# Decoder layer on eight cores: the end of self-attention and the work around the first norm in another order

## The chip, the cores and the metric

One Trainium2 chip, eight cores. Each core runs the same program on one of eight batch elements; the cores exchange nothing. The time is device microseconds from start to end of the slowest core, lower is better. Within a core TensorE (PE, with its weight loads PEld), VectorE (DVE), ScalarE (ACT), GpSimd (POOL) and the DMA queues (SP issues nearly all of them) run side by side, each in its own fixed order, and meet at semaphores.

## The reference, cut to what matters

T = 128 rows of x per core, width 512, context of 128 rows. Three blocks, each with a residual and a norm:

```python
x = layernorm(x + self_attn(x))        # 32 heads of 16, 8 key/value heads, rope, causal, softmax, @ Wo
x = layernorm(x + cross_attn(x, ctx))  # 32 heads of 128, 4 key/value heads, keys and values of [ctx, x], @ Wo
x = layernorm(x + ffn(x))              # x @ base.T + bias, plus two of eight low-rank experts
```

The cross-attention's four weights are large: Wq 512x4096, Wk and Wv 512x512, Wo 4096x512, all float32.

## The kernel before

Everything is written out by hand, an instruction list for each engine with explicit semaphores; there is no scheduler, so the order in the code is the order on the engine.

**Self-attention** works in eight waves (one for each key/value head, four query heads in each). For a wave, PE makes the scores in a PSUM bank (banks 2 to 5, wave w in bank 2 + w % 4), DVE takes the negated maximum, ACT the exponentials (`exponentials`), PE transposes the four probability blocks into bank 0 or 1 (`transpose_probs`), and ACT or, for waves 1, 3 and 5, DVE copies them to SBUF (`probs_copy`, tile `pt`). Two waves make a chunk c of 128 columns: `weigh_values(c)` makes the sums of the probabilities (`SUM`) and the weighted values (`AT`), DVE divides one by the other (`attn_normalized`, tile `attn_t`), and `project_out(c)` adds the chunk's product with `wo` to bank 7 (`WO_ACC`). `SUM` is one place, bank 6, for all four chunks; `AT` is bank 6 for chunks 0 and 1 and bank 2 for 2 and 3. So `weigh_values(c)` waits until chunk c - 1 is normalized (`at_copied`). The queries are made in two halves; `queries_scaled(half)` on ACT brings the transposed queries from PSUM to `qt`, with the scale.

**First norm.** `layer_norm(0, WO_ACC, x1_ready)` on DVE with `deviation(0)` on ACT gives x1; `transpose_x1` on PE, then `rows_high` (ACT) and `rows_low` (DVE) split the transposed x1 in a high and a low float32r part, `xth` and `xtl`.

**Cross-attention** multiplies float32 as three float32r products (low x high, high x low, high x high). Its weights come as a stream of blocks of 1 MB, each four pieces of 128x512: block 0 is Wk, 1 Wv, 2, 3, 5, 7 ... 15 are eight query blocks, the others eight output blocks. SP loads a block into one of four raw buffers once the low halves of the block four before are made. ACT makes the high half of a piece (`weights_high`, in the order of the stream, `wh`; POOL does blocks 0 and 1), POOL the low half (`wl`, L343) and counts it in `w_split`, and PE waits for that count. `project_keys(0)` and `project_values(0)` make keys and values of the context, which need nothing of self-attention but free banks; `project_keys(1)`, `project_values(1)` and `project_queries` need the split x1. Each of these is twelve products of 128x512. Then a loop over 16 units of two heads makes scores, softmax, transposes, values and output, and the next queries among them. `bring_table` loads an activation table on ACT ahead of its use (square root before the norm, exponential before the cross softmax).

The body of PE's list between the last transposes and the first cross scores, before:

```python
transpose_probs(6); weigh_values(2); project_out(1); transpose_probs(7); weigh_values(3); project_out(2); project_out(3)
project_keys(0, (0, 1, 2)); transpose_x1(); project_keys(0, (3,)); project_values(0, (0,)); project_keys(1)
transpose_keys(0); project_values(0, (1, 2, 3)); project_queries(0); transpose_keys(1); project_values(1, (0,))
```

Of the kernel before, what the change touches and what calls it, by code (L numbers as in the profile page):

```python
# [20 lines left out]
ALU = mybir.AluOpType  # L21
# [6 lines left out]
C = D // P  # L28
# [49 lines left out]
def decoder(nc, x, xt_in, context, sa_wq, sa_wkv, sa_wo, stream, lora, base_b, table, out):  # L78
    with ExitStack() as ctx:
# [127 lines left out]


        QB, KVB, QTB, KTB = bank[0], bank[1], (bank[1], bank[6]), bank[6]
        SC, SUM, WO_ACC = bank[2:6], bank[6][:, 0:T], bank[7]  # L210
        KB, VB, KXB, X1B = (bank[4], bank[0]), bank[1], bank[2], (bank[3], bank[5])
        XS, XPT, XO, XQT, XQ, XY = bank[0:2], bank[2:4], bank[4], bank[5], bank[6], bank[7]
        WARM_START, WARM_NORM = 6, 6
# [2 lines left out]
        def PT(w):  # L216

            return bank[1] if w % 2 == 0 else bank[0]

        def AT(c):  # L220

            return bank[6][:, T:2 * T] if c < 2 else bank[2][:, 0:T]

        DVE_WAVES = (1, 3, 5)
        ACT_WAVES = [w for w in range(NS) if w not in DVE_WAVES]
# [140 lines left out]
        def _(pe):  # L366
# [91 lines left out]
            def transpose_probs(w):  # L458
                pe.wait_ge(exp_done, w + 1)
                if w == 0:  # L460

                    pe.wait_ge(qt_copied, 1)
                elif w == 1:

                    pe.wait_ge(roped_q, 2)
                else:
                    pe.wait_ge(*PT_COPIED(w - 2))
                transpose_blocks(PT(w), [probs[:, w % 2, j, :] for j in range(GS)]).then_inc(pt_ready, 1)

            def by_quadrant(o, c, stationary):  # L470


                for e in range(2):
                    for quad in range(4):
                        w, i = 2 * c + quad // 2, 2 * (quad % 2) + e
                        mm = pe.matmul(o[quad * QUAD:(quad + 1) * QUAD, 0:T], stationary(w, (1 - e) * HD),  # L476
                                       pt[:, w % 4, i, :], start=(e == 0), stop=(e == 1), skip_group_check=True)
                return mm

            def weigh_values(c):  # L480

                for w in (2 * c, 2 * c + 1):
                    pe.wait_ge(*PT_COPIED(w))
                if c == 0:

                    pe.wait_ge(qt_copied, 2)
                    pe.wait_ge(made, 11)
                else:
                    pe.wait_ge(at_copied, c)
                if c == 2:  # L490

                    pe.wait_ge(exp_done, 5)
                by_quadrant(SUM, c, lambda w, o: onepad[:, o:o + QUAD]).then_inc(sum_ready, 1)
                by_quadrant(AT(c), c, lambda w, o: vpad[:, w, o:o + QUAD]).then_inc(at_ready, 1)

            def project_out(c):
# [141 lines left out]
            transpose_probs(5)  # L638
            project_out(0)
            transpose_probs(6)  # L640
            weigh_values(2)
            project_out(1)
            transpose_probs(7)
            weigh_values(3)
            project_out(2)
            project_out(3)

            project_keys(0, (0, 1, 2))
            transpose_x1()
            project_keys(0, (3,))  # L650
            project_values(0, (0,))
            project_keys(1)
            transpose_keys(0)
            project_values(0, (1, 2, 3))
            project_queries(0)
            transpose_keys(1)
            project_values(1, (0,))
# [60 lines left out]
        def _(act):  # L718
# [59 lines left out]
            def keys_copy(src):  # L778
                act.wait_ge(k_done, src + 1)
                if src == 1:  # L780
                    act.wait_ge(kx_ready, 1)
                copy(kraw[:], KB[src][:]).then_inc(k_copied, 1)
# [59 lines left out]
            exponentials(0)  # L842
            exponentials(1)
            probs_copy(0)
            queries_scaled(1)
            exponentials(2)
            exponentials(3)
            probs_copy(2)
# [5 lines left out]
            probs_copy(6)  # L854
            probs_copy(7)
            bring_table(ACT.Sqrt)
            weights_high(3)
            deviation(0)
            weights_high(1)
            rows_high(X1B, x1t_ready, x1_hi)  # L860
            keys_copy(0)
            bring_table(ACT.Exp)
            weights_high(4)
            keys_high(0)
            keys_copy(1)
            weights_high(2)
            values_high(0)
            weights_high(6)
            queries_copy(0)
            keys_high(1)  # L870
            queries_high(0)
            values_high(1)
            weights_high(1)
            cross_exp(0)
            weights_high(2)
            queries_copy(1)
# [37 lines left out]
        def _(dve):  # L914
# [30 lines left out]
            def rope_q(half):  # L945
# [4 lines left out]
                dve.tensor_tensor(qrot[:, half].rearrange("p (j r n) -> p r j n", j=2, r=NS // 2), r1, r2, ALU.add)\  # L950
                    .then_inc(roped_q, 1)

            def probs_copy(g):
                dve.wait_ge(pt_ready, g + 1)
                if g >= 4:

                    dve.wait_ge(at_ready, g // 2 - 1)
                dve.tensor_copy(pt[:, g % 4], chunked(PT(g))).then_inc(pt_copied_dve, 1)
# [8 lines left out]
            def attn_normalized(c):  # L967
                dve.wait_ge(sum_ready, c + 1)
                if c < 2:

                    dve.wait_ge(at_ready, c + 1)
                link(dve.reciprocal(share_of[:, c % 2, :], SUM))
                dve.wait_ge(at_ready, c + 1)
                dve.tensor_tensor(attn_t[:, c, :], AT(c), share_of[:, c % 2, :], ALU.mult).then_inc(at_copied, 1)

# [105 lines left out]
            negated_maximum(2)  # L1081
            rope_q(1)
            negated_maximum(3)
            probs_copy(1)
            negated_maximum(4)
            negated_maximum(5)
# [10 lines left out]


            rows_low(X1B, x1_hi, x1_split)
            keys_low(0)  # L1100
            values_low(0)
            keys_low(1)
            queries_low(0)
            cross_max(0)
# [99 lines left out]
```

## Time and profile before

| | |
|---|---|
| three timed runs | 150.64 us in the middle (149.59 to 150.77) |
| the profiled execution | 149.43 us |
| its span, slowest core (core 5) | 147.6 us; the eight cores 143.4 to 147.6 |
| PE busy | 132.9 us (90%) |
| POOL busy | 106.2 us (72%) |
| ACT busy | 94.4 us (64%) |
| DVE busy | 85.7 us (58%) |
| DMA | 24.06 MB, mean 163 GB/s |

All times below are microseconds from the start of the span on core 5, unless another core is named. A busy share tells little here: PE's share is high because products are pipelined and their modelled ends overlap, so what counts is from the start of one to the start of the next. The chain of waits says what set the end; idle time that a row shows in brackets is that of the engine just before it, with what ended it.

### The profile page before, as it was taken

The numbers are of one execution on the slowest core, as the hardware profiler recorded it, in microseconds if no ns is written. First come the engines' busy times: TensorE is split into PE (matmuls) and PEld (weight loads), VectorE is DVE, ScalarE is ACT, GpSimd is POOL, SyncE is SP. The second block draws the span as 40 slices with busy tenths as digits, with TensorE's granted clock in tenths as the row PEclk, the third lists the DMA queues.
The fourth block names the chain that finished last, engine by engine and source line by source line (L and its number), as shares of the span: only waits on it lengthen the run. The fifth ranks groups of instructions, "written<-read, shape, count | busy, mean of one in ns | idle before, by whom it ended". The sixth has DMA issues, their size and how long they took to land.

```text
span 147.6 us, 2480 instructions; the slowest of 8 cores (143.4 to 147.6 us)
## 1 busy us (share of the span) xinstructions
PE 132.9 (90%) x838; PEld 104.6 (71%) x838; DVE 85.7 (58%) x202; ACT 94.4 (64%) x229; POOL 106.2 (72%) x109
## 2 busy tenths in 40 slices
PE   7765978998899989999999999999999999899960
PEld 2454756664578868989988998899979977664730
DVE  0023464874631136687768667776676698736742
ACT  4002259767479958999798789887986344433351
POOL 6004999920938999999999999999999999400000
PEclk9999599999999999999999999999999999999996
DMA  5899999936035076448655855584564000000002
GB/s 138 140 288 337 294 295 342 353 131 251 4 67 222 13 271 240 138 195 284 186 149 238 284 182 155 233 282 151 169 257 147 7 0 0 0 0 0 4 0 71
DMA packets 4770, 24.06 MB, mean 163 GB/s; under 512 B 659, under 2 KB 915, under 8 KB 2326
## 3 DMA queue, kind: packets, MB, share of 16 engines
q1 hardware_dynamic: 4614, 23.77, 49.0%
q8 instruction: 7, 0.11, 0.3%
q10 hardware_dynamic: 144, 0.13, 0.3%
q14 instruction: 5, 0.04, 0.1%
HBM read 23.64 MB, written 0.26 MB: 162 GB/s over the span
## 4 chain that ended last, share of the span: by engine, by line
PE 69%; DVE 11%; ACT 9%; DMA 5%; issue 2%; SPq 1%; ACTq 0%
PE bank L378 44%; PE bank L369 11%; DMA wq<-in_wq 5%; ACT wh L722 4%; PE bank L412 3%; PE bank L453 3%; PE bank L476 3%; PE bank L500 3%; DVE stats L981 2%; ACT L824 1%; DVE qrot L950 1%; ACT kraw L722 1%; DVE xol L924 1%; PE bank L705 1%; PE bank L442 1%
## 5 line engine op out<-in xcount | busy, mean ns | idle before, releaser
L343 POOL TENSOR_TENSOR wl<-raw,wh 128x512 fp32r<-128x512 f32 x72 | 90.2, 1284 | 10.2 <-ACT wh L722 9.6
L722 ACT ACTIVATE wh<-raw 128x512 fp32r<-128x512 f32 x64 | 35.4, 634 | 0.0
L722 ACT ACTIVATE xpth<-bank 128x512 fp32r<-128x512 f32 x16 | 9.6, 600 | 14.3 <-PE bank L369 14.2
L378 PE MATMUL bank<-wh,xtl 128*128 128x512 f32 x40 | 17.0, 425 | 0.0
L378 PE MATMUL bank<-wh,xth 128*128 128x512 f32 x40 | 15.8, 394 | 0.0
L378 PE MATMUL bank<-wl,xth 128*128 128x512 f32 x40 | 15.7, 394 | 0.0
L809 ACT ACTIVATE bank<-bank,xmax 128x256 f32<-128x256 f32 x32 | 14.3, 449 | 0.3 <-DVE xmax L1048 0.3
L1057 DVE TENSOR_SCALAR xp<-bank,xsum 128x256 f32<-128x256 f32 x32 | 14.0, 480 | 0.6
L378 PE MATMUL bank<-wh,xol 128*128 128x512 f32 x32 | 13.0, 406 | 0.3
L1048 DVE TENSOR_REDUCE xmax<-bank 128x2 f32<-128x512 f32 x16 | 11.0, 686 | 3.8 <-PE bank L378 3.8
L1069 DVE CAST xoh<-bank 128x256 fp32r<-128x256 f32 x16 | 6.8, 422 | 10.5 <-PE bank L378 10.5
L924 DVE TENSOR_TENSOR xptl<-bank,xpth 128x512 fp32r<-128x512 f32 x16 | 11.0, 688 | 3.1 <-ACT xpth L722 3.0
L378 PE MATMUL bank<-wl,xoh 128*128 128x512 f32 x32 | 12.5, 391 | 0.0
L378 PE MATMUL bank<-wh,xoh 128*128 128x512 f32 x32 | 12.5, 391 | 0.0
L756 ACT ACTIVATE probs<-bank,smax 128x128 f32<-128x128 f32 x32 | 8.9, 390 | 2.9 <-DVE smax L964 2.9
L369 PE MATMUL bank<-ident,xp 128*128 128x128 f32 x64 | 9.7, 274 | 0.3 <-DVE xp L1057 0.3
L378 PE MATMUL bank<-kh,xql 128*128 128x256 f32 x32 | 9.5, 297 | 0.0
L378 PE MATMUL bank<-xpth,vl 128*128 128x256 f32 x32 | 9.2, 289 | 0.1
L378 PE MATMUL bank<-kh,xqh 128*128 128x256 f32 x32 | 9.1, 283 | 0.0
L378 PE MATMUL bank<-xpth,vh 128*128 128x256 f32 x32 | 9.0, 283 | 0.0
L378 PE MATMUL bank<-xptl,vh 128*128 128x256 f32 x32 | 9.0, 283 | 0.0
L378 PE MATMUL bank<-kl,xqh 128*128 128x256 f32 x32 | 9.0, 282 | 0.0
(151 smaller groups left out, 281.8 us busy)
## 6 DMA issues: line engine op xcount, KB each, us to landing
raw<-in_stream SPq DMA_DIRECT2D x18, 1024.0 KB, 5.4
wq<-in_wq SPq DMA_DIRECT2D x4, 256.0 KB, 8.0
raw<-in_stream SPq DMA_DIRECT2D x2, 512.0 KB, 9.1
wo<-in_wo SPq DMA_DIRECT2D x1, 1024.0 KB, 15.9
raw<-in_lora SPq DMA_DIRECT2D x1, 528.0 KB, 3.5
wkv<-in_wkv SPq DMA_DIRECT2D x2, 256.0 KB, 5.0
xt<-in_xt SPq DMA_DIRECT2D x1, 256.0 KB, 3.0
cx_raw<-in_context SPq DMA_DIRECT2D x1, 256.0 KB, 8.5
```

Source lines behind the costliest of these rows:

```text
L343: pool.tensor_tensor(piece(wl, n, j), piece(raw, n, j), piece(wh, n, j).bitcast(F32), ALU.subtract).then_inc(w_split, 1)
L369: last = pe.transpose(dst[:, j * P:(j + 1) * P], s, ident[:])
L378: mm = pe.matmul(o, l, r, start=(first and i == 0), stop=(last and i == len(ops) - 1), skip_group_check=True)
L412: mm = pe.matmul(QB[:, HALVES[a]], xt[:, c, :], wq[:, a, c, :], start=(c == 0), stop=(c == C - 1), skip_group_check=True)
L453: mm = pe.matmul(SC[r][:, 2 * j * T:2 * (j + 1) * T], qt[rows, 2 * half + j, :], kt[rows, half, :], start=False, stop=(j == 1), skip_group ...
L722: return act.activation(o, i, ACT.Copy, scale=scale)
L756: last = act.activation(probs[:, g % 2, i, :], SC[g % len(SC)][:, i * T:(i + 1) * T], ACT.Exp, bias=smax[:, g % len(SC), i:i + 1])
L809: last = act.activation(s, s, ACT.Exp, bias=xmax[:, u % 2, j:j + 1], accum_out=xsum[:, u % 2, 0, j:j + 1])
L924: return dve.tensor_tensor(o, whole, high.bitcast(F32), ALU.subtract)
L1048: dve.tensor_reduce(xmax[:, u % 2, :], XS[u % 2][:, :].rearrange("p (j k) -> p j k", j=2), AX_X, ALU.max, negate=True).then_inc(xmax_set, 1)
L1057: last = dve.tensor_scalar(xp[:, u % 2, j, :], XS[u % 2][:, j * KEYS:(j + 1) * KEYS], xsum[:, u % 2, 1, j:j + 1], None, ALU.mult)
L1069: link(dve.tensor_copy(xoh[:, u % 2], XO[:, 0:2 * T]))
```

## The change

Five things are reordered. Nothing is computed differently.

1. On PE the transposes of wave 7 go ahead of `weigh_values(2)`, `weigh_values(3)` follows at once, and `project_out(1)`, `(2)`, `(3)` stand in a row.
2. Chunk 3 has banks of its own, `SUM` in bank 3 and `AT` in bank 5. It no longer waits for the normalization of chunk 2, but for all eight exponentials.
3. Behind the projections all of `project_keys(0)` and the first chunk of `project_values(0)` stand ahead of `transpose_x1`, and the other three chunks of `project_values(0)` right behind it, ahead of `project_keys(1)`.
4. ACT's `weights_high` are spread anew (17 pieces before the first cross exponential, as before), and `values_high(0)` comes earlier, with the exponential table behind it. DVE's `values_low(0)` goes ahead of `keys_low(0)`.
5. `queries_scaled(1)` moves from ACT to DVE.

```diff
-        SC, SUM, WO_ACC = bank[2:6], bank[6][:, 0:T], bank[7]
+        SC, WO_ACC = bank[2:6], bank[7]
...
+        def SUM(c):
+
+            return (bank[6] if c < C - 1 else bank[3])[:, 0:T]
+
         def AT(c):
 
-            return bank[6][:, T:2 * T] if c < 2 else bank[2][:, 0:T]
+            return bank[6][:, T:2 * T] if c < 2 else bank[2][:, 0:T] if c == 2 else bank[5][:, 0:T]
...
-                else:
+                elif c < C - 1:
                     pe.wait_ge(at_copied, c)
                 if c == 2:
 
                     pe.wait_ge(exp_done, 5)
-                by_quadrant(SUM, c, lambda w, o: onepad[:, o:o + QUAD]).then_inc(sum_ready, 1)
+                if c == C - 1:
+
+                    pe.wait_ge(exp_done, NS)
+                by_quadrant(SUM(c), c, lambda w, o: onepad[:, o:o + QUAD]).then_inc(sum_ready, 1)
...
             transpose_probs(6)
+            transpose_probs(7)
             weigh_values(2)
+            weigh_values(3)
             project_out(1)
-            transpose_probs(7)
-            weigh_values(3)
             project_out(2)
             project_out(3)
 
-            project_keys(0, (0, 1, 2))
+            project_keys(0)
+            project_values(0, (0,))
             transpose_x1()
-            project_keys(0, (3,))
-            project_values(0, (0,))
+            project_values(0, (1, 2, 3))
             project_keys(1)
             transpose_keys(0)
-            project_values(0, (1, 2, 3))
...
             probs_copy(0)
-            queries_scaled(1)
             exponentials(2)
...
             bring_table(ACT.Sqrt)
-            weights_high(3)
+            weights_high(4)
             deviation(0)
-            weights_high(1)
+            weights_high(2)
+            keys_copy(0)
             rows_high(X1B, x1t_ready, x1_hi)
-            keys_copy(0)
+            weights_high(2)
+            values_high(0)
             bring_table(ACT.Exp)
-            weights_high(4)
+            weights_high(2)
             keys_high(0)
             keys_copy(1)
             weights_high(2)
-            values_high(0)
-            weights_high(6)
             queries_copy(0)
             keys_high(1)
             queries_high(0)
+            weights_high(3)
             values_high(1)
-            weights_high(1)
+            weights_high(2)
             cross_exp(0)
...
+            def queries_scaled(half):
+
+                dve.wait_ge(qt_ready, half + 1)
+                dve.tensor_scalar(qt[:, 2 * half:2 * half + 2, :], QTB[half][:, 0:2 * T].rearrange("p (c n) -> p c n", c=2),
+                                  HD ** -0.5, None, ALU.mult).then_inc(qt_copied, 1)
...
             negated_maximum(3)
+            queries_scaled(1)
             probs_copy(1)
...
             rows_low(X1B, x1_hi, x1_split)
+            values_low(0)
             keys_low(0)
-            values_low(0)
```

What stands on PE at the end of self-attention before, from the projection of chunk 0 on (`ident,probs` are transposes of a wave, `pt,onepad` and `pt,vpad` one weighing, `wo,attn_t` a projection; the last row holds two of them):

```order
L500 MATMUL bank7<-wo,attn_t 128x512
L369 MATMUL bank1<-ident,probs 128x128 x4
L476 MATMUL bank6<-pt,onepad 32x128 x8
L476 MATMUL bank2<-pt,vpad 32x128 x8
L500 MATMUL bank7<-wo,attn_t 128x512
L369 MATMUL bank0<-ident,probs 128x128 x4
L476 MATMUL bank6<-pt,onepad 32x128 x8
L476 MATMUL bank2<-pt,vpad 32x128 x8
L500 MATMUL bank7<-wo,attn_t 128x512 x2
```

And in the changed kernel, from the same projection on, on PE:

```order
L507 MATMUL bank7<-wo,attn_t 128x512
L373 MATMUL bank1<-ident,probs 128x128 x4
L373 MATMUL bank0<-ident,probs 128x128 x4
L480 MATMUL bank6<-pt,onepad 32x128 x8
L480 MATMUL bank2<-pt,vpad 32x128 x8
L480 MATMUL bank3<-pt,onepad 32x128 x8
L480 MATMUL bank5<-pt,vpad 32x128 x8
L507 MATMUL bank7<-wo,attn_t 128x512 x3
```

The transposes of wave 7 moved up past a weighing and a projection, the two weighings meet, and the second of them writes banks 3 and 5.

PE around the transposes of x1 before, from the third context product of the keys on (`cx` is the context, `wh0`/`wl0` are pieces of Wk and `wh1`/`wl1` of Wv, `x1` is transposed, `xt` is the split x1):

```order
L378 MATMUL bank4<-wh0,cxl 128x512
L378 MATMUL bank4<-wl0,cxh 128x512
L378 MATMUL bank4<-wh0,cxh 128x512
L369 MATMUL bank3<-ident,x1 128x128 x2
L369 MATMUL bank5<-ident,x1 128x128 x2
L378 MATMUL bank4<-wh0,cxl 128x512
L378 MATMUL bank4<-wl0,cxh 128x512
L378 MATMUL bank4<-wh0,cxh 128x512
L378 MATMUL bank1<-wh1,cxl 128x512
L378 MATMUL bank1<-wl1,cxh 128x512
L378 MATMUL bank1<-wh1,cxh 128x512
L378 MATMUL bank0<-wh0,xtl 128x512
```

And in the changed kernel, on PE, from the fourth one on:

```order
L382 MATMUL bank4<-wh0,cxl 128x512
L382 MATMUL bank4<-wl0,cxh 128x512
L382 MATMUL bank4<-wh0,cxh 128x512
L382 MATMUL bank1<-wh1,cxl 128x512
L382 MATMUL bank1<-wl1,cxh 128x512
L382 MATMUL bank1<-wh1,cxh 128x512
L373 MATMUL bank3<-ident,x1 128x128 x2
L373 MATMUL bank5<-ident,x1 128x128 x2
L382 MATMUL bank1<-wh1,cxl 128x512
L382 MATMUL bank1<-wl1,cxh 128x512
L382 MATMUL bank1<-wh1,cxh 128x512
```

Six products moved from behind the transposes of x1 to ahead of them (15 stand there instead of nine), and the context's other value products follow them directly.

ACT from behind the square root on before, up to the copy of the first raw queries (`wh` are high halves, `xth` x1, `kraw`/`kh` keys, `vh` values, `qraw` queries):

```order
L722 ACTIVATE wh<-raw 128x512
L722 ACTIVATE xth<-bank 128x256 x2
L722 ACTIVATE kraw<-bank 128x512
L824 ACT_TABLE_LOAD
L824 ACTIVATE unread<-eps 128x1
L722 ACTIVATE wh<-raw 128x512 x4
L722 ACTIVATE kh<-bank 128x4x128
L722 ACTIVATE kraw<-bank 128x512
L722 ACTIVATE wh<-raw 128x512 x2
L722 ACTIVATE vh<-bank 128x512
L722 ACTIVATE wh<-raw 128x512 x6
L722 ACTIVATE qraw<-bank 128x512
```

The same stretch of ACT in the changed kernel:

```order
L728 ACTIVATE wh<-raw 128x512 x2
L728 ACTIVATE kraw<-bank 128x512
L728 ACTIVATE xth<-bank 128x256 x2
L728 ACTIVATE wh<-raw 128x512 x2
L728 ACTIVATE vh<-bank 128x512
L830 ACT_TABLE_LOAD
L830 ACTIVATE unread<-eps 128x1
L728 ACTIVATE wh<-raw 128x512 x2
L728 ACTIVATE kh<-bank 128x4x128
L728 ACTIVATE kraw<-bank 128x512
L728 ACTIVATE wh<-raw 128x512 x2
L728 ACTIVATE qraw<-bank 128x512
```

The six high halves ahead of `qraw` became two; the pieces stand in pairs, and three of them went behind the high half of the queries.

## Rows read from the trace of the kernel before

**Rows 1.** Spans of the cores: the slowest one, with its granted clock.
```profile
core 5: 147.6 us, clock 0.979
```
**Rows 2.** Chain that ended last, core 5, in time order: start us, us, what.
```profile
20.55 0.45 DVE qrot L950
...
22.45 0.40 ACT qt L722
...
29.38 0.59 PE bank L369 x4
...
33.64 0.45 PE bank L369 x4
34.11 0.61 ACT pt L722
34.81 1.08 PE bank L476 x32
35.89 2.10 PE bank L500 x4
38.01 0.71 DVE stats L981
...
97.97 4.18 PE bank L378 x24
...
107.66 4.46 PE bank L378 x24
```
**Rows 3.** Timeline of PE, 31 to 42 us: start, us, instruction [idle before <-releaser].
```profile
31.50 0.64 PE L476 MATMUL bank<-pt,onepad 128*32 128x128 f32 x16 [0.23 <-issue]
...
39.64 0.39 PE L378 MATMUL bank<-wh,cxh 128*128 128x512 f32 x1
40.64 0.89 PE L369 MATMUL bank<-ident,x 128*128 128x128 f32 x4 [0.62 <-DVE x L1000]
```
**Rows 4.** Timeline of DVE, 29 to 36 us.
```profile
30.72 0.68 DVE L958 COPY pt<-bank 128x512 f32<-128x512 f32 x1
32.20 0.96 DVE L972 RECIPROCAL share_of<-bank 128x128 f32<-128x128 f32 x1 [0.80 <-PE bank L476]
33.20 0.29 DVE L974 TENSOR_TENSOR attn_t<-bank,share_of 128x128 f32<-128x128 f32 x1
```
**Rows 5.** The page's groups by line: count, busy us, mean ns, idle before.
```profile
L1057 DVE TENSOR_SCALAR xp<-bank,xsum 128x256 f32<-128x256 f32 x32 | 14.0, 480 | 0.6
```
**Rows 6.** Timeline of PE, 51 to 56 us, up to the first cross scores.
```profile
51.53 0.39 PE L378 MATMUL bank<-wl,xth 128*128 128x512 f32 x1
51.76 0.40 PE L378 MATMUL bank<-wh,xth 128*128 128x512 f32 x1
52.62 0.66 PE L369 MATMUL bank<-ident,qraw 128*128 128x128 f32 x4 [0.46 <-ACT qraw L722]
...
55.22 0.28 PE L378 MATMUL bank<-kh,xql 128*128 128x256 f32 x1
```
**Rows 7.** Timeline of ACT, 48 to 57 us.
```profile
48.84 3.23 ACT L722 ACTIVATE wh<-raw 128x512 fp32r<-128x512 f32 x6
...
53.31 0.60 ACT L722 ACTIVATE xqh<-bank 128x512 fp32r<-128x512 f32 x1 [0.26 <-PE bank L369]
55.42 0.60 ACT L722 ACTIVATE vh<-bank 128x512 fp32r<-128x512 f32 x1 [1.51 <-PE bank L378]
...
56.86 0.45 ACT L809 ACTIVATE bank<-bank,xmax 128x256 f32<-128x256 f32 x1 [0.32 <-DVE xmax L1048]
```
**Rows 8.** Timeline of POOL, 30 to 130 us: its long run of low halves.
```profile
44.98 75.11 POOL L343 TENSOR_TENSOR wl<-raw,wh 128x512 fp32r<-128x512 f32 x60 [3.16 <-ACT wh L722]
```
**Rows 9.** Timeline of PE's weight loads, 107 to 109 us.
```profile
107.65 0.19 PEld L378 LDWEIGHTS bank<-wh,xtl 128*128 128x128 f32 x1 [0.24 <-POOL wl L343]
```
**Rows 10.** Chain that ended last in core 0's window 14 to 24 us.
```profile
17.75 1.37 DVE qrot L950
```
**Rows 11.** Windows of core 5: us, busy (count) of PE, PEld, DVE, ACT, POOL, PEclk, DMA.
```profile
15.00:18.00 3.00, 3.00 (x19) 2.17 (x20) 1.05 (x2) 0.32 (x2) 2.84 (x5) 0.51 1.00 302
```

More of the change, by code:

```diff
@@ L971, in attn_normalized @@
                     dve.wait_ge(at_ready, c + 1)
-                link(dve.reciprocal(share_of[:, c % 2, :], SUM))
+                link(dve.reciprocal(share_of[:, c % 2, :], SUM(c)))
                 dve.wait_ge(at_ready, c + 1)
```

## Prediction

> **What bounds the kernel now.** I read the cores first: core 5 is the slowest, 147.6 us [rows 1], and its program took 149.43 us, so 1.8 us lie around the span. Then the chain that ended last. Between 22 and 38 us it runs on TensorE (PE) and leaves it for waits: for the scaled queries from ScalarE at 22.45 and for the copy of the last transposed probabilities at 34.11 [rows 2]. The norm follows. From 53 to 117 us the chain is PE without a gap, except one: a stretch of 24 products that takes 4.18 us in each earlier round takes 4.46 at 107.66 [rows 2]. The reader is to see that an early microsecond is kept if nothing in that long stretch becomes the limit. That nothing is VectorE (DVE) or ScalarE (ACT), but GpSimd (POOL) is close: its 60 low halves run without a hole from 44.98 for 75.11 us, 1.252 each [rows 8], and the weight load at 107.65 waited 0.24 for one [rows 9]. I call T the end of the output projection (38.01, the norm's first row [rows 2]) and C the first cross scores (55.22 [rows 6]). T to C is 17.21.
>
> **The change, part by part.** *Scaled queries of half 1, ACT to DVE.* ACT's row is 0.40, and the scores wait for it [rows 2]. DVE's tensor_scalar of the same size from a bank takes 0.480 in the mean of 32 [rows 5]; its cast of 128x256 would be a little less. I take +0.10 on the path. DVE's copy of wave 1 moves behind it by half a microsecond, hidden by four score products and four transposes on PE. Exponentials 2 and 3 start earlier on ACT and win nothing, since PE is in a row from there. Bound from below 0; from above: the rope's tensor_tensor, which reads two SBUF operands, took 0.45 on core 5 and 1.37 on core 0 beside a busy POOL [rows 2, 10]. Were the new instruction held like that, it would cost 0.9. I take the nearer row, since L1057 too reads a bank beside a busy POOL.
> The Trainium skill ("GPSIMD Engine Reference", Specifications) says that POOL's SBUF interfaces contend with DVE instructions that have two SBUF inputs or a two-port mode, and ("VectorE: DVE Perf Modes", Why PSUM operands drop a tier) that an fp32 PSUM operand keeps DVE at one element a cycle. By that rule the rope can be late and the scaled queries can't: the sum stands; if both were held it would be 0.9 less.
>
> *End of self-attention.* Before: the fourth weighing starts at 34.81 because transposes (33.64, 0.45), then ACT's copy (34.11, 0.61) must come first, with nothing between on PE [rows 2]. Now the last transposes stand right behind those of wave 6, ahead of the third weighing. They wait for DVE's copy of wave 5, which starts 30.72 and lasts 0.68 [rows 4], the same copy that the third weighing waited for at 31.50 [rows 3]. So PE: transposes 0.59 (the value of a group after a product, 29.38 [rows 2]), two weighings 1.08 each, three projections 1.05 + 2.10 (the row 2.10 holds two) [rows 2]. Sum 5.9, against 38.01 - 31.50 = 6.51. ACT copies wave 7 during the third weighing (0.61 against 1.08). DVE's two normalizations are 1.25 each (0.96 and 0.29 [rows 4]; the first begins 0.7 behind a weighing's start): the last is ready 3.9 behind 31.50, and the last projection starts at 4.85. The separate banks carry this: one pair for all chunks would make the fourth weighing wait for the third's normalization. Gain 0.6, less the 0.10: T' = T - 0.5.
>
> *Norm's wait filled.* The x1 transposes can start 40.64 - 38.01 = 2.63 behind T [rows 2, 3]. Now nine context products stand ahead (the ninth at 39.64), and a product follows the last after 0.23 [rows 3, 6], so PE is free at 39.87 and stands 0.77 (the profile says 0.62, as it counts a product's modelled end). With 15 products PE is busy until 3.5 behind T': nothing idle, x1 waits 0.85 instead. Behind the transposes now come nine context products rather than six, so the split of x1 (ACT and DVE) is covered better. Gain 0.77.
>
> *ACT's order.* Today six high halves start at 48.84 and take 3.23 [rows 7], and the raw queries behind them are late: a product would have followed 51.76 after 0.23, and the transposes start at 52.62 [rows 6]. That is 0.63. Now two pieces stand there, ended more than half a microsecond before the query products; the copy of 0.6 then has the four key transposes and three value products (1.1 together) over it, less 0.3 for the signals. Gain 0.63. At the other joints: the context's value copy is ready behind its nine products, and its split is needed 6 us later; the key copies are due long after their products. What is late next: block 5 gets three pieces ahead of the value copy and two behind it where there was one, so the first cross exponential starts 0.49 + 2 x 0.54 = 1.57 behind the copy at 55.42 rather than at 56.86 [rows 7]: +0.13, and the second exponential, already just in time, hands it to PE. I take a loss of 0.15, between 0 and 0.3.
>
> *GpSimd's limit.* Today piece 50 of the 60, the second of block 15, is done at 44.98 + 50 x 1.252 = 107.6, which is what 107.65 waited for; 4.46 - 4.18 = 0.28. Now POOL's row has holes (blocks 3 and 4 are fed two by two) and becomes continuous at block 5, whose first high half stands behind the high half of the queries. That copy starts at 53.31 today [rows 7]; plus 0.5 for it and 0.7 for the piece gives 54.5 = C - 0.7. Today block 5 starts at 44.98 + 8 x 1.252 = 55.0 = C - 0.2. POOL gains 0.5 on C, more than the 0.28 wanted, even after the 0.15 above the wait is gone. Gain 0.28. Block 2's four pieces come some 2 us earlier and nobody waits for them. SP's stream loads wait for low halves and start earlier with them; nothing is added to that queue.
>
> *Sum.* 0.5 + 0.77 + 0.63 + 0.28 - 0.15 = 2.0. The profiled execution would go from 149.43 to 147.4. The three timed runs before have 150.64 in the middle, 1.2 above it; against that median the forecast is 148.6 (-1.35%). Each cost was read on core 5; the waits at these four places look the same on the others.
>
> **The rivals.** (1) *One large term doesn't come*, because the wait only changes its name: PE stands for raw queries still (ACT between T and C has the same number of pieces and a table load), or the last transposes wait longer for DVE. For it: today's chain runs through ACT in this stretch. Against it: the six pieces that made it late are spread. Gain 2.0 - 0.6 = 1.4: 149.2. If all three early terms vanish, the change does nothing: 150.6.
> (2) *The clock.* On core 5 PE was granted 0.51 from 15 to 18 [rows 11], 1.2 instead of 2.4 GHz, right after it had waited for the rope and the first scaled queries; 3 us at half clock hold 1.5 us of work at full, so it cost some 1.5. The thinnest stretch that the change touches is around the scaled queries. Were it to fall there once more, 148.6 + 1.5 = 150.1; were core 5's own fall missing, 147.1. By the Trainium skill ("TensorE: Matmul & The Clock Gate", Part 1) activity releases the throttle and idleness brings it back; the fuller norm stretch speaks for the change by that, and the sum would stay.
> (3) *Slower: GpSimd late.* From block 5's first piece to piece 50 are 42 x 1.252 = 52.6 us, and PE can't pass that. If the new feed starts block 5 later than today's 55.0, the kernel is slower by the excess. For it: more holes in POOL's row than before, and ACT's weights now stand behind four PE results. Against: my start is 52.5, 2.5 earlier. A start 1 us after the threshold, 56.0, would give 151.6.
>
> **How the numbers follow.** Forecast as summed: 0.60, its own range 148.0 to 149.2 (0 to 0.3 at ACT, 0 to 0.9 at the queries, 0.3 at the transposes). Rival 1: 0.21. Rival 2: clock lost 0.09, clock won 0.06. Rival 3: 0.04. Range 147.3 to 149.9: it leaves out rival 3, the lost clock, some of the won clock and the case of no effect. A measurement of this kernel tells about 1% from no change: below 149.1 is faster. The forecast gives 0.54 of its 0.60, rival 1 0.10, the won clock 0.06: faster 0.70; same 0.26, slower 0.04.
>
> **What would show it.** After: no wait of a weighing for ACT's pt (0.7 now) and T - (start of the transposes of wave 7) near 5.9; no PE wait for x at the norm; no wait for qraw; C - T near 15.8; PE's 24-product stretches all at 4.18; POOL's continuous run starting some 0.7 before C. Wrong would be: a qt row on DVE above 0.6, PE waiting for wl, T to C above 16.5, or a granted clock below 1 between 20 and 40 us.

## The result, and the profile after

The changed kernel ran in 146.34 us, the median of four runs (145.04 to 163.42), against 150.52 for the kernel before (149.59 to 150.77). The ratio is 0.970, with a 95% interval of 0.962 to 0.979. The profiled execution took 146.26 us, 3.17 less than the 149.43 of before. Six more runs of the unedited kernel, below, had 147.69 in the middle. Executions in which cores of one die were granted a clock of about 0.8 (163.42 here, 160.72 in run 7, 158.69 in run 8, one of 164.54 of the kernel before) are left out of all medians and counts behind this section, and all ratios compare only runs within 1.5% of a kernel's fastest.

I forecast 148.6, in a range from 147.3 to 149.9. The sign was right; the gain was half as large again as I had summed.

Spans and granted clocks of two of the cores, changed kernel:
```profile
core 5: 143.9 us, clock 0.981
core 6: 144.5 us, clock 0.971
```
The slowest core is 144.5 where it was 147.6 [rows 1]. Core 5 stands for both kernels in what follows, since from 20 us on it had the full clock in both. Its chain of waits after the change, from the second half's queries to the norm's fill:
```profile
21.93 0.44 DVE qt L962
22.36 0.14 issue
22.50 1.13 PE bank L457 x8
...
30.24 0.69 DVE pt L970
30.93 0.14 issue
31.07 0.63 PE bank L373 x4
31.70 1.88 PE bank L480 x64
33.58 2.77 PE bank L507 x6
36.35 3.43 PE bank L382 x15
39.78 0.44 PE bank L373 x4
40.22 4.88 PE bank L382 x21
...
49.47 0.44 PE bank L373 x4
49.90 6.20 PE bank L382 x32
```
In [rows 2] this chain left TensorE (PE) for ScalarE's (ACT's) pt at 34.11 and, behind the projections, for the norm at 38.01. Both exits are gone: from 31.07 on it never leaves PE. Its timeline shows the same joints with their waits:
```profile
31.07 0.63 PE L373 MATMUL bank<-ident,probs 128*128 128x128 f32 x4 [0.28 <-DVE pt L970]
31.63 0.65 PE L480 MATMUL bank<-pt,onepad 128*32 128x128 f32 x16
...
33.51 2.84 PE L507 MATMUL bank<-wo,attn_t 128*128 128x512 f32 x6
...
39.62 0.60 PE L373 MATMUL bank<-ident,x 128*128 128x128 f32 x4
39.98 0.48 PE L382 MATMUL bank<-wh,cxl 128*128 128x512 f32 x1
...
49.30 0.60 PE L373 MATMUL bank<-ident,qraw 128*128 128x128 f32 x4
...
51.83 0.28 PE L382 MATMUL bank<-kh,xql 128*128 128x256 f32 x1
```
The waits for x and for qraw of [rows 3, 6] have no bracket any more, so PE doesn't wait there.

Four joints measure where the time went: **W**, the first weighing of values; **T**, the norm's first row; **C**, the first cross scores (T and C as in the prediction); **N**, the second norm's first row. Each distance is the difference of two starts in the timelines of PE and VectorE (DVE), in us:

| core 5 | W | T | C | N | W to T | T to C | C to N |
|---|---|---|---|---|---|---|---|
| before | 24.63 | 38.01 | 55.22 | 133.41 | 13.38 | 17.21 | 78.19 |
| changed | 24.15 | 36.39 | 51.83 | 129.70 | 12.24 | 15.44 | 77.87 |

The other cores have the same distances within 0.05, wherever the clock was at 1.00. In the mean of the cores these are 13.39, 17.20, 78.15 before and 12.24, 15.46, 77.87 after: -1.15, -1.74 and -0.28. Ahead of W, the way from the first transposed probabilities of wave 1 to the second half's scores grew from 1.85 to 1.89. Behind N nothing moved. Sum: **-3.1 us on each core**.

GpSimd's (POOL's) low halves after the change, core 5, and one of PE's 24-product stretches from that core's chain:
```profile
34.45 10.02 POOL L347 TENSOR_TENSOR wl<-raw,wh 128x512 fp32r<-128x512 f32 x8 [4.55 <-ACT wh L728]
45.05 5.04 POOL L347 TENSOR_TENSOR wl<-raw,wh 128x512 fp32r<-128x512 f32 x4 [0.59 <-ACT wh L728]
51.13 65.06 POOL L347 TENSOR_TENSOR wl<-raw,wh 128x512 fp32r<-128x512 f32 x52 [1.04 <-ACT wh L728]
```
```profile
104.27 4.18 PE bank L382 x24
```
The unbroken run of [rows 8] now has two holes and starts its last part at 51.13, 0.70 ahead of C; the stretch that took 4.46 at 107.66 [rows 2] takes 4.18, and the wait of [rows 9] is gone.

### The profile page after: what moved, and what is told of

Read it like the earlier page. It is cut to its first block, busy times and chain, and to the rows that moved or that the text cites. A ratio compares the mean times of both kernels' runs of the same rounds, so it can differ in the third digit from the quotient of the medians.

```text
span 144.5 us, 2480 instructions; the slowest of 8 cores (140.4 to 144.5 us)
## 1 busy us (share of the span) xinstructions
PE 133.5 (92%) x838; PEld 105.9 (73%) x838; DVE 86.4 (60%) x203; ACT 94.0 (65%) x228; POOL 106.2 (74%) x109
## 4 chain that ended last, share of the span: by engine, by line
PE 83%; DVE 12%; issue 2%; ACT 1%; DVEq 0%
PE bank L382 53%; PE bank L373 11%; PE bank L480 3%; PE bank L457 3%; PE bank L416 3%; PE bank L446 2%; PE bank L507 2%; PE bank L397 2%; PE bank L405 2%; DVE qrot L956 1%; DVE stats L993 1%; DVE share_of L984 1%; PE bank L424 1%; DVE xol L930 1%; PE bank L711 1%
```

## The experiments

All runs were made on one chip per group, each group beside the kernel before. Its 47 runs there had medians of 150.54, 150.32 and 149.69 by group, 150.33 over all. "Low cores" are those with a mean granted clock under 0.985, out of all cores in all runs of a kernel. What each was to tell apart: whether the gain sits at the four places of my sum, which edit carries it, and what the rest of the difference is. The medians of so few runs stray by a microsecond and more around what the stretches of the trace say, so the size of each part is read from the trace, and the medians stand beside it.

**1. The end of self-attention alone.** The kernel before, with only the order of the end and the banks of the last chunk. `SUM` and `AT` become functions of the chunk as in the change.
```diff
             transpose_probs(6)
-            weigh_values(2)
-            project_out(1)
             transpose_probs(7)
+            weigh_values(2)
             weigh_values(3)
+            project_out(1)
```


> The kernel before with only the end of self-attention reordered and chunk 3 on its own banks; the rest as before. Let T be the start of the norm's bn_stats, W the first weighing, C the first cross scores, N the second norm's bn_stats. Theory of stages: the parts of the change add up. W to T goes from 13.38 to 12.24, T to C stays 17.20, C to N stays 78.15 (GpSimd's feed starts from T too, so its 0.28 wait stays). Time about 150.5 - 1.1 = 149.4. Rival (the summed prediction's view): W to T falls by 0.6 only and the rest of the 1.1 came from the scaled queries or the early weights; then W to T is 12.8 and the time 149.9.


Median 148.66 (147.01 to 149.75, four runs), 1.9 under its group's kernel before. W to T 12.24, T to C 17.20, C to N 78.14. The whole gain of this part is here, and it is 1.15, not the 0.6 of my sum.

**2. The changed kernel with the last chunk on the banks of the one before.** As in the kernel before, the fourth weighing then waits for the third's normalization.
```diff
         def SUM(c):
-            return (bank[6] if c < C - 1 else bank[3])[:, 0:T]
+            return bank[6][:, 0:T]
...
-            return bank[6][:, T:2 * T] if c < 2 else bank[2][:, 0:T] if c == 2 else bank[5][:, 0:T]
+            return bank[6][:, T:2 * T] if c < 2 else bank[2][:, 0:T]
...
-                elif c < C - 1:
+                else:
                     pe.wait_ge(at_copied, c)
...
-                if c == C - 1:
-
-                    pe.wait_ge(exp_done, NS)
```


> The changed kernel with chunk 3 back on the banks of chunk 2 and the wait for chunk 2's normalization in front of its weighing; the new order stays. Theory: the fourth weighing waits for a reciprocal and a product (0.7 + 1.25 behind the start of the third, which itself lasts 0.9), so it starts 1.1 later, and W to T is 12.24 + 1.1 = 13.3, nothing left of the gain at this place; the first normalization of the two still runs beside it. Time +1.1, 147.4. Rival: the new order alone keeps half of the gain, W to T 12.8.


W to T 13.51 on the six cores that kept their clock from W on; median 149.97 (147.48 to 151.47, five runs), 2.3 over the unedited kernel in the same group, where the expectation had 1.1. PE's timeline, core 1:
```profile
31.11 0.65 PE L480 MATMUL bank<-pt,onepad 128*32 128x128 f32 x16 [1.06 <-DVE attn_t L983]
...
32.12 2.84 PE L504 MATMUL bank<-wo,attn_t 128*128 128x512 f32 x6
```
The new order without its banks is 0.1 slower than the old one (13.39). The wait for ACT's pt merely becomes a wait for DVE's attn_t. So the new order gains nothing here without its banks. The banks without the order weren't run; in the old order they would have had nothing to clear, since the fourth weighing waited there for ACT's pt until 34.72 [rows 2], and the third chunk was normalized at 33.49 [rows 4].

**3. The fill undone.** The changed kernel with PE's order around the x1 transposes as before: six products fewer ahead of them, the last three value chunks behind the key transposes. ACT's list is the new one, with its key and value copies where this order wants them; DVE makes the key lows ahead of the value lows, as before.
```diff
-            project_keys(0)
-            project_values(0, (0,))
+            project_keys(0, (0, 1, 2))
             transpose_x1()
-            project_values(0, (1, 2, 3))
+            project_keys(0, (3,))
+            project_values(0, (0,))
             project_keys(1)
             transpose_keys(0)
+            project_values(0, (1, 2, 3))
```


> The changed kernel with PE's order around the x1 transposes as before (nine context products ahead of them, six value chunks behind the key transposes) and ACT's copies in the order that fits it; high halves as spread in the change. Theory: the wait that the fill removed was 0.77 ahead of the x1 transposes and 0.36 between their halves, so T to C is 15.46 + 1.13 = 16.6, C to N 77.87, time 146.3 + 1.1 = 147.4. Rival (the prediction's term of 0.77): T to C 16.2, time 147.0. If the value copy's later place makes the feed late as well, C to N grows above 77.9.


Median 148.11 (146.34 to 148.87, six runs), ratio to before 0.987 (0.979 to 0.995). T to C 16.52 on all cores, C to N 77.88. So ACT's order is worth 17.20 - 16.52 = 0.68 and the fill 16.52 - 15.46 = 1.06. The excess of the fill over my 0.77 is visible in the chain of core 0, then in its timelines of PE and DVE:
```profile
36.21 0.44 PE bank L373 x2
36.65 0.01 issue
36.66 0.44 PE bank L373 x2
```
```profile
36.21 0.89 PE L373 MATMUL bank<-ident,x 128*128 128x128 f32 x4 [0.58 <-DVE x L1013]
36.85 0.48 PE L382 MATMUL bank<-wh,cxl 128*128 128x512 f32 x1
```
```profile
35.61 0.99 DVE L1013 TENSOR_SCALAR x<-bank,meanvar,rms 128x256 f32<-128x256 f32 x2
```
The four transposes come here as two pairs: the second pair, at 36.66, waits for the second half of x, which DVE ends at 36.60. From the transposes' start to the next product it is 0.64 (36.21 to 36.85), where it is 0.36 in the changed kernel with x complete (39.62 to 39.98 above). That second wait, 0.28, is what the fill brings beyond the 0.77; it hid in the busy time of the row.

**4. ACT's order undone.** The changed kernel with ACT's list of before (and DVE's key lows ahead of its value lows).
```diff
-            weights_high(4)
+            weights_high(3)
             deviation(0)
-            weights_high(2)
-            keys_copy(0)
+            weights_high(1)
             rows_high(X1B, x1t_ready, x1_hi)
...
             weights_high(2)
+            values_high(0)
+            weights_high(6)
             queries_copy(0)
...
```


> The changed kernel with ACT's list of high halves, the value copy and the exponential table in the order of before (and DVE's two low halves with it). Theory of GpSimd's feed: blocks 3 onward start 7.0 behind T as in the kernel before, and piece 50 of the 60 is done at T + 69.6 whatever PE does. PE then waits for raw queries again (T to C about 16.1) and waits some 1.4 for low halves later (C to N about 79.2), so T to N is 95.3 as before, and the time is 150.5 - 1.1 = 149.3: the norm's filled wait is worth nothing without ACT's new order. Rival (the terms add up one by one): T to C 16.1, C to N 78.15 at most, time 147.3.


Median 149.91 (149.13 to 152.79, ten runs), ratio 1.007 (0.997 to 1.017), 40 of 80 cores low. W to T is 12.24, so 1.15 is gained there and all of it lost behind T. Both expectations missed. T to C is 18.08 on the only core that kept its clock (core 1) and 19.1 to 19.6 on the seven others; C to N is 77.86 to 78.35, not 79.2. PE's and ACT's timelines and the windows of core 0, then the windows of core 1 (columns as in [rows 11], with GB/s last):
```profile
49.73 0.66 PE L373 MATMUL bank<-ident,qraw 128*128 128x128 f32 x4 [1.90 <-ACT qraw L728]
```
```profile
45.95 3.23 ACT L728 ACTIVATE wh<-raw 128x512 fp32r<-128x512 f32 x6
49.07 0.60 ACT L728 ACTIVATE qraw<-bank 128x512 f32<-128x512 f32 x1
```
```profile
48.00:49.00 1.00, 0.00 (x0) 0.00 (x0) 0.00 (x0) 1.00 (x3) 1.00 (x2) 1.00 0.90 377
...
51.00:52.00 1.00, 1.00 (x4) 0.81 (x3) 0.69 (x1) 0.02 (x1) 1.00 (x2) 0.52 0.00 0
52.00:53.00 1.00, 1.00 (x4) 0.72 (x4) 0.00 (x0) 0.00 (x0) 1.00 (x2) 0.50 0.80 147
```
```profile
49.00:50.00 1.00, 0.00 (x0) 0.00 (x0) 0.00 (x0) 1.00 (x3) 1.00 (x2) 1.00 0.68 123
...
52.00:53.00 1.00, 1.00 (x6) 0.81 (x5) 0.69 (x1) 0.08 (x1) 1.00 (x2) 1.00 0.63 262
```
The raw-query copy starts 14.81 behind T (34.26 on this core) where it started 13.96 behind before (51.97 to 38.01): the fill puts nine value products ahead of the key transposes, which come 8.57 behind T instead of 7.54, and ACT's old list stands still for them. So the fill and ACT's list aren't two terms that add: the fill without the new list is a loss of 0.88 (18.08 against 17.20), and with the new list a gain of 1.06 (run 3). And a wait of 1.9 us on PE was followed on seven cores of eight by the clock at its lower level, which costs 1 to 1.5 more.

**5. The scaled queries back on ACT.** The changed kernel with that one call moved back.
```diff
             probs_copy(0)
+            queries_scaled(1)
             exponentials(2)
```


> The changed kernel with the scaled queries of half 1 back on ACT. Theory: from the transposes of wave 1 to the second half's scores 1.85 instead of 1.89, W to T unchanged at 12.24; the time is the same within 0.3%. Rival: exponentials 2 and 3 on ACT were what let the last copies be on time, and W to T grows here by some tenths.


Median 147.06 (146.32 to 149.72, five runs), ratio 0.981 (0.971 to 0.990). The chain of core 0:
```profile
18.86 0.39 ACT qt L728
...
19.39 1.13 PE bank L457 x8
```
ACT's 0.39 against DVE's 0.44: wave 1 to the second scores is 1.84 again instead of 1.89, and W to T, T to C and C to N are unchanged. This edit costs 0.05 and buys nothing.

**6. The changed kernel once more.**


> The changed kernel once more, unedited, for more runs beside the kernel before. Theory: the stages (W to T, T to C, C to N) account for 3.1 us on each core and the rest of the first difference of 4.2 is in how often and for how long a core is granted half clock between 13 and 28 us. So the cores below 0.985 are some 4 in 10 in the kernel before and 3 in 10 here, the slowest core is one of them in most runs, and the time is 3.1 to 4.2 below. Rival: there is another part of the change that the one profile hid, and with more runs the difference goes over 4.2 with equal shares of low cores.


Median 147.69 (145.31 to 149.56, six runs), ratio 0.982 (0.973 to 0.992). That is 2.6 under the 150.32 of its own group, less than the 3.1 of the joints and than the 3.1 to 4.2 expected; low cores were 13 of 48 here and 67 of 136 there, in the shares expected. With the first three runs that makes nine, 146.43 in the middle: 3.9 under the 150.33 of before. The slowest core was a low core in 8 of these 9 runs, and in 42 of the 47 of before. So the time of most runs is that of a core that lost its clock. In the first profiled execution of the changed kernel it was core 6, and it lost it where the kernel was already past its waits:
```profile
16.00:18.00 2.00, 0.40 (x5) 0.19 (x3) 1.97 (x5) 2.00 (x8) 1.92 (x3) 1.00 1.01 352
...
20.00:23.00 3.00, 3.00 (x20) 1.95 (x24) 1.61 (x3) 0.17 (x1) 2.84 (x4) 0.52 1.02 333
```
```profile
17.99 0.63 PE L373 MATMUL bank<-ident,probs 128*128 128x128 f32 x4 [1.60 <-DVE qrot L956]
...
19.88 1.87 PE L457 MATMUL bank<-kt,qt 32*128 32x256 f32 x8 [0.61 <-DVE qt L962]
```
The first fence is core 6's windows, the second its PE timeline. Its way from the second scores to W took 2.84 instead of 1.65 and W to T 14.20 instead of 12.24, 3.15 lost. Cores 3, 5 and 7 were granted 0.50 for two to three us between 13 and 19 us, as core 5 was before [rows 11]; one minus the granted clock, summed over these us, is 1.7, an estimate of the most that it can have cost them.

**7. Zero products in the waits.** Five products of zeros, added into a bank (bank 7) in four of PE's waits between 10 and 20 us; the computation is unchanged. Once on the changed kernel, again in more rounds, and once on the kernel before.
```diff
+            def keep_busy(n):
+                zero = nc.const_aps.tensor(0.0, [P, D // 2], F32)
+                for _ in range(n):
+                    pe.matmul(WO_ACC[0:1, 0:D // 2], zero[:, 0:1], zero, start=False, stop=False, skip_group_check=True)
...
             transpose_k()
+            keep_busy(1)
             transpose_q(0)
+            keep_busy(1)
             scores(0, range(NS // 2))
...
             transpose_probs(0)
+            keep_busy(2)
             transpose_probs(1)
...
             transpose_q(1)
+            keep_busy(1)
             scores(1, (0, 1))
```


> The changed kernel with five extra PE products that add zeros to bank 7 (one column, 256 wide, in the four waits for the rope and the scaled queries); they stand in idle time, so the stages stay as they are. Theory of luck: about 1 us of the 4.2 between the kernels is neither in the stages nor in the change; it is in which cores meet half clock between 13 and 27 us and in when the first weights land. If short idle stretches let the clock fall, this kernel shows fewer cores below 0.985 than the changed one (which had 3, 1 and 3 of 8 in its undisturbed runs) and is 0.5 to 1.5 faster, 145.3. Rival: the falls don't follow idleness of this size, the same number of cores fall, time 146.3 to 146.6.

> The kernel before with the same five zero products in its four waits and nothing else. Theory: with no core at half clock its time is that of its rare clean runs, 147.2 to 147.6, which is 3.1 above the changed kernel with the same products (144.1): then the stages are the whole of the change, and the clock the rest. Rival: the waits at the end of self-attention and at the norm also let the clock fall in the kernel before; then some cores stay below 0.985 and the time is 148 or more.

> The kernel of busy once more, unedited, in more rounds: the changed kernel with five products of zeros added into bank 7 in four waits of the self-attention's start and middle (computation unchanged). Theory (the slowest core of the changed kernel is the one that lost clock after a wait of TensorE, and the zero products keep that from happening): no core of an undisturbed run below a mean granted clock of 0.985, stages as in the changed kernel (12.24, 15.46, 77.9), median 144.0 to 145.3, about 3 us under the 147 that the changed kernel ran in its ten undisturbed runs. Rival (busy's three runs were luck, the changed kernel itself had one at 145.04): a fifth to a third of the cores under 0.985 again and a median of 146 to 148.

| | runs | median, us | range | low cores |
|---|---|---|---|---|
| before | 47 | 150.33 | 146.99 to 154.75 | 149 of 376 |
| before with zero products | 10 | 148.28 | 147.44 to 151.13 | 1 of 80 |
| changed | 9 | 146.43 | 145.04 to 149.56 | 20 of 72 |
| changed with zero products | 9 | 144.51 | 143.95 to 145.39 | 0 of 72 |

Ratios to before: 0.987 (0.983 to 0.991) for before with zero products; 0.959 (0.951 to 0.967) and 0.979 (0.967 to 0.990) for the two groups of the changed one. The second group's kernel before had three runs at 146.99 to 147.81, with one low core in 24 between them, which brings its ratio nearer to 1; the medians there are 144.78 against 149.69, and 144.10 against 150.54 in the first group. The first of these runs won more than the 0.5 to 1.5 expected (144.10 where 146.26 was the median of the changed kernel's first three, which had 4, 1 and 2 low cores); the repetition came out as expected. The kernel before with zero products fitted neither expectation: the low cores are gone, but the time is 148.28 and not 147.2 to 147.6. Where the zero products stand in PE's timeline of core 0:
```profile
11.85 0.59 PE L404 MATMUL bank<-const-float32-0.0 128*1 128x256 f32 x2
...
16.13 1.03 PE L404 MATMUL bank<-const-float32-0.0 128*1 128x256 f32 x4
17.85 0.63 PE L373 MATMUL bank<-ident,probs 128*128 128x128 f32 x4 [0.70 <-DVE qrot L966]
```
The joints are the changed kernel's (12.24, 15.44, 77.89). Ahead of them, where the products stand, a core that isn't low spans 141.9 in the mean with them and 142.0 without (145.2 and 144.9 on the kernel before), so by the runs they cost nothing, or 0.3 at most. They win 1.9 on the changed kernel and 2.1 on the one before: the falls of the clock cost both about the same. With the falls out of both kernels, the change is worth 148.28 - 144.51 = 3.8 by the medians and 145.21 - 141.86 = 3.4 by the mean span of a core, against 3.1 by the joints. So what is left besides the joints isn't the falls of the clock; where it lies, or whether it is chance, isn't shown. The changed kernel with zero products has the lowest median of all that were run.

**8. Half of the zero products.** Only the first two calls, then only the last two.
```diff
             transpose_k()
-            keep_busy(1)
+            keep_busy(0)
```


> The changed kernel with zero products in the first two of the four waits alone (one ahead of the second half's... keys' and queries' transposes each, 10 to 13 us), none around 16 to 20 us; computation unchanged. If the falls are released by the waits at 12 to 14 us (as cores 3, 5 and 7 of the profiled run of the changed kernel, with the clock at 0.50 from 14 on), they go, and the one kind that starts near 20 us (core 6, TensorE 0.40 busy in 16 to 18) stays: 1 in 8 to 1 in 16 cores below 0.985, median 145 to 147. If all of the falls come from the waits at 16 to 20: about a quarter of the cores below 0.985 and a median near 147.

> The changed kernel with zero products in the last two of the four waits alone (two between the transposes of the probabilities of waves 0 and 1, one behind the second half's query transposes, 16 to 20 us); computation unchanged. If the falls are released by the waits at 10 to 14 us: about a fifth of the cores keep a mean clock below 0.985 and the median stays at 146.5 to 148. If by those at 16 to 20: none or 1 in 24, and 144 to 145.3 as busy.


First two alone: median 146.50 (144.48 to 148.61, ten runs), 14 of 80 cores low. Last two alone: 145.94 (143.98, 145.94 and 148.78), 4 of 24 low. Neither half does it (1 in 6 of the cores low in both, where 1 in 8 to 1 in 16 was expected of the first); both together left none of 72. Core 0's windows with the first two alone show the fall near 20 us that was left:
```profile
16.00:18.00 2.00, 0.76 (x5) 0.42 (x4) 1.88 (x5) 2.00 (x9) 1.92 (x3) 1.00 1.03 381
...
20.00:22.00 2.00, 1.86 (x9) 1.22 (x10) 0.78 (x2) 0.12 (x1) 1.92 (x3) 0.64 1.04 332
```
Three runs are few for the last two alone; that falls remain there is shown, their share isn't.

## Why the prediction was too small

The terms of the sum, each beside what the joints measured:

| term | forecast | measured | by |
|---|---|---|---|
| scaled queries on DVE | +0.10 | +0.05 | run 5 |
| end of self-attention | -0.60 | -1.15 | run 1 |
| norm's wait filled | -0.77 | -1.06 | run 3 |
| ACT's order | -0.63 | -0.68 | run 3 |
| GpSimd's limit | -0.28 | -0.28 | C to N |
| ACT late at the first cross exponential | +0.15 | 0 | C to N |
| sum | -2.0 | -3.1 | |

**The step that failed most is "two weighings 1.08 each, three projections 1.05 + 2.10", the term of the end of self-attention.** The mechanism was right: the wait for pt went. The work behind it was priced too high, by rows of the chain [rows 2]. From start to start, in the timeline above, core 5:

| | forecast | measured | from, to |
|---|---|---|---|
| transposes of wave 7 | 0.59 | 0.56 | 31.07, 31.63 |
| two weighings | 2.16 | 1.88 | 31.63, 33.51 |
| three projections, to T | 3.15 | 2.88 | 33.51, 36.39 |
| sum | 5.9 | 5.32 | |

A row of the chain counts an instruction's modelled end, and it can hold a wait. The weighing priced at 1.08 started at 34.81 [rows 2] and was followed after 1.01 (35.82, below), and two in a row take 0.94 each. The row "35.89 2.10 PE bank L500 x4" [rows 2], which I took for the work of two projections, held a wait. Its weight loads in the kernel before, then the second and third projection's in the changed one, with DVE's last normalization, core 5:
```profile
35.82 0.30 PEld L500 LDWEIGHTS bank<-wo,attn_t 128*128 128x128 f32 x2 [0.20 <-issue]
36.84 0.30 PEld L500 LDWEIGHTS bank<-wo,attn_t 128*128 128x128 f32 x2 [0.73 <-DVE attn_t L974]
```
```profile
34.05 0.19 PEld L507 LDWEIGHTS bank<-wo,attn_t 128*128 128x128 f32 x1 [0.24 <-issue]
...
34.91 0.19 PEld L507 LDWEIGHTS bank<-wo,attn_t 128*128 128x128 f32 x1 [0.24 <-DVE attn_t L986]
```
```profile
34.52 0.29 DVE L986 TENSOR_TENSOR attn_t<-bank,share_of 128x128 f32<-128x128 f32 x1
```
The second projection stood 0.73 for the last normalized chunk, of which 0.24 stands between these loads without a wait too. It wasn't lost in full: from the first of the two projections to T it was 2.19 (35.82 to 38.01), and two in a row would take 2.88 - 0.86 = 2.02 (a projection follows the one before after 0.86: 34.05, 34.91), so the wait cost about 0.2, an estimate from these rows. The chain counted it as busy PE. In the new order the last projection had to wait no longer, as I had worked out, but with hardly anything to spare: the last chunk is normalized at 34.81 and its weights load at 34.91, 3.74 and 3.84 behind the transposes, where I had 3.9 and 4.85. PE can't become faster there without meeting DVE.

**The second is "PE is free at 39.87 and stands 0.77".** Right as far as it goes, but behind it the four transposes held a wait for the second half of x. In the kernel before, core 5:
```profile
41.29 0.47 PE L378 MATMUL bank<-wh,cxl 128*128 128x512 f32 x1
```
That is 0.65 behind the transposes' 40.64 [rows 3], where it is 0.36 in the changed kernel: 0.29 more, as in run 3.

**The loss of 0.15 at the first cross exponential didn't come.** C to N shrank by exactly GpSimd's 0.28. The exponential did start later behind C, by 0.09 (1.73 after 1.64), but no wait of PE followed. The term had a bound of nothing and should have been left there, as I had no row for a wait of PE behind it.

What held: ACT's order, by 0.05; GpSimd, in its price, in the wait that went and in the start of its last run (forecast C - 0.7, measured C - 0.70); the scaled queries, which DVE took in 0.42 to 0.44 on all eight cores beside a busy POOL, near its row on a bank [rows 5] and not like the rope's 1.37 [rows 10], which went up to 1.46 in the changed kernel. By the Trainium skill ("VectorE: DVE Perf Modes", Why PSUM operands drop a tier, with "GPSIMD Engine Reference", Specifications) an fp32 operand in PSUM keeps DVE in the mode that doesn't meet GpSimd; the trace agrees.

The forecast for the profiled execution was 147.4, and it came at 146.26: 1.1 too much, which is the difference of the two sums. That it fits so well is in part luck. The slowest cores were different ones, core 5 before and core 6 after, and core 6 had lost 3.15 to the clock; the mean span of the eight cores went from 145.2 to 142.6 in these two executions, by 2.6. On the medians 1.1 more came on top in the first four runs (148.6 against 146.34), since I had added the 1.2 by which the median of before lay above its profiled execution. Such an offset depends on which core falls, and where, and that changes from run to run. Over nine runs the part left besides the joints is 0.8 by the medians (3.9 less 3.1) and 0.3 by the means of the run times (150.30 less 146.89 is 3.4). Low cores were 28% of 72 here and 40% of 376 before; runs 1, 2, 3 and 5 had 27 to 38%, run 4 with its new wait 50%. That this difference comes from the change isn't shown, and it doesn't account for the part left, which stays with the zero products (run 7).

The rivals: that a large term would not come (149.2) was wrong, with each at its size or above. The clock did fall after the rope's wait in both kernels, and it didn't decide between them. I named a clock below 1 between 20 and 40 us as a sign of error: it was there on core 6, yet not by the change, since the zero products took it away at waits that both kernels have, and core 2 of run 1, whose scaled queries are the old ones, had it too (W to T 14.36). GpSimd late (151.6) was excluded by its start at 51.13. What a missing cover costs, which I had priced at 0.6 for ACT's order, was 18.08 - 15.46 = 2.6 in run 4, and more with the clock.

## To carry to other kernels

A duration in the chain that covers several instructions can hold a wait and a modelled end: before it is used as the price of work, look at its weight loads, and take the price from start to start where the same work stands in a row. Two edits that each fill or clear a wait in one stretch are priced together, since the second may be what keeps the first from being a loss. Where eight cores share one finish and one of them often runs at half clock after a short wait, products of zeros in those waits are worth a try: they won 1.9 to 2.1 us here, next to the 3.1 of the reordering, and narrowed the range of the changed kernel's runs from 4.5 to 1.4.

## What the runs showed of the hardware

I had not expected how little waiting came ahead of some falls to 1.2 GHz. PE was busy 0.40 us of 16 to 18 and the clock stood at 0.50 to 0.52 from 20 to 26 (core 6, run 6), and it was busy 0.76 of the same window and at 0.64 in 20 to 22 (core 0, run 8). The same wait is no sure sign: core 1 of the kernel before was busy 0.38 of 16 to 18 and kept 1.00, and core 1 in run 4 idled as long as core 0 and kept it too. In these falls the lower level stands where PE is busy again, so that the row which is slow isn't the row to mend. By the Trainium skill ("TensorE: Matmul & The Clock Gate", Part 1) activity releases the throttle and idleness brings it back. The trace agrees, and in this kernel products whose operands are all zero count as such activity: 1 low core in 152 with them in both kernels, 169 in 448 without.
